# y split into its two f16 parts and turned by transposing DMA; a third bank for context; z turned ahead of the residual wait

**Profile.** One profiled execution on the slowest core, in us unless ns is written; L12 is line 12 of the kernel. 1 busy time (PEld: TensorE's weight loads), 2 busy tenths in 40 slices (PEclk: granted clock), 3 DMA queues, 4 the chain that ended last, 5 costly groups with the idle time before them and its releaser, 6 DMA issues.

```text
span 1360.6 us, 30547 instructions
## 1 busy us (share of the span) xinstructions
PE 1139.8 (84%) x8568; PEld 682.5 (50%) x8569; DVE 760.0 (56%) x1992; ACT 659.9 (49%) x1231; POOL 577.2 (42%) x587
## 2 busy tenths in 40 slices
PE   4999889988899898999840787999998887888885
PEld 2555445454454544545310554555565565666663
DVE  4567657667576675765878312222224556565665
ACT  4867557475574655747432221222223544545544
POOL 5144582754727547375386121222221323223234
PEclk9999999999999898999975788999998989898897
DMA  7134362643725527063596576666556666566672
GB/s 248 63 78 109 94 156 78 158 139 81 170 79 156 140 71 172 16 164 79 171 257 241 126 196 173 156 153 142 147 136 139 175 170 170 163 167 170 171 178 70
DMA packets 298962, 194.67 MB, mean 143 GB/s; under 512 B 246380, under 2 KB 250476, under 8 KB 298736
## 3 DMA queue, kind: packets, MB, share of 16 engines
q1 hardware_dynamic: 277424, 125.77, 39.0%
q0 software_dynamic: 21440, 67.66, 14.8%
HBM read 62.99 MB, written 80.04 MB: 105 GB/s over the span
## 4 chain that ended last, share of the span: by engine, by line
SPq 31%; issue 20%; POOL 16%; PE 14%; DVE 11%; ACT 4%; DMA 3%; DVEq 1%; POOLq 0%; ACTq 0%
SPq L422 12%; SPq L407 11%; POOL slot_lists L520 10%; PE s_ps L1211 7%; PE c_ps L1231 5%; SPq L431 4%; POOL x L545 3%; POOL rstd_c L513 2%; SPq L439 2%; DMA zT<-z 1%; DMA sT<-slot_lists 1%; PE h_ps L1323 1%; POOL rstd_z L513 1%; PE s_ps L1217 1%; DVE st_c L793 1%
## 5 line engine op out<-in xcount | busy, mean ns | idle before, releaser
L1323 PE MATMUL h_ps<-sT,w_hi 128*128 128x128 f16 x2240 | 286.0, 239 | 98.4 <-DMA sT<-slot_lists 96.5
L1323 PE MATMUL h_ps<-sT,w_lo 128*128 128x128 f16 x1120 | 259.0, 236 | 0.0
L1323 PEld LDWEIGHTS h_ps<-sT,w_hi 128*128 x2240 | 156.7, 106 | 165.6 <-issue 116.9
L1231 PE MATMUL c_ps<-y_hi,p_hi 128*128 128x512 f16 x512 | 196.9, 385 | 35.6 <-ACT ctxn L615 35.6
L740 ACT ACTIVATE h<-h_ps,b_col 128x128 f32<-128x128 f32 x280 | 80.0, 368 | 242.3 <-PE h_ps L1323 242.2
L1231 PE MATMUL c_ps<-y_lo,p_hi 128*128 128x512 f16 x512 | 196.8, 384 | 0.0
L1231 PE MATMUL c_ps<-y_hi,p_lo 128*128 128x512 f16 x512 | 196.6, 384 | 0.0
L1109 DVE TENSOR_TENSOR h_lo<-h,h_hi 128x512 f16<-128x512 f32 x70 | 48.5, 693 | 250.1 <-ACT h_hi L747 250.1
L520 POOL DMA_INDIRECT slot_lists<-z,slot x128 | 144.7, 1131 | 44.8 <-issue 33.3
L566 POOL DMA_INDIRECT lower_sum<-yo,zin x70 | 69.0, 985 | 213.3 <-DVE yo L1116 202.7
L615 ACT ACTIVATE ctxn<-c_ps,off_c,rstd_c 128x512 f32<-128x512 f32 x64 | 49.8, 777 | 203.3 <-DVE off_c L802 203.3
(11 more groups left out here) (171 smaller groups left out, 2153.2 us busy)
## 6 DMA issues: line engine op xcount, KB each, us to landing
yl<-lower_sum SPq DMA_DIRECT2D x70, 256.0 KB, 2.8
xres<-in_L_attn_x SPq DMA_DIRECT2D x64, 256.0 KB, 2.7
y<-in_L_attn_x SPq DMA_DIRECT2D x7, 2048.0 KB, 8.3
stage<-in_L_ffn_w SPq DMA_DIRECT2D x16, 512.0 KB, 6.0
slot_lists<-pad SPq DMA_DIRECT2D x21, 260.0 KB, 2.8
lower_sum<-pad SPq DMA_DIRECT2D x14, 256.0 KB, 6.5
sT<-slot_lists SPq DMA_TRANSPOSE x140
zin<-slot_lists SPq DMA_DIRECT2D x140, 4.0 KB, 1.7
```

The lines of the kernel that those rows point to most:

```text
L1231: last = pe.matmul(c_ps[t % 2][:, :], l[:, j, rows], r[:, j, :], start=(j == 0 and i == 0), stop=(j == T - 1 and i == 2))
L1323: last = pe.matmul(h_ps[c % 2][:, rows], l, sT[:, c % 6, s, kk, :], start=(k == 0 and i == 0), stop=(k == KD - 1 and i == 2))
```

**Starting point.**

- time, median of 3 runs: 1364.21 us (1360.72 to 1369.19)
- the profiled execution: 1362.52 us, span 1360.6 us
- granted clock of TensorE, mean: 0.937
- busy: TensorE, VectorE, ScalarE, GpSimd: 1139.8, 760.0, 659.9, 577.2 us
- packets of the core's 16 DMA engines: 298962, 194.67 MB, 246380 of them under 512 B

**Reference program.**

```python
B, S, D = 8, 1024, 512            # x: (B, S, D) float32
def layernorm(x): m = mean(x); v = var(x); return (x - m) / sqrt(v + 1e-5)

y = layernorm(x)
scores = einsum('bid,bjd->bij', y, y)
attn = softmax(scores, axis=1)
context = einsum('bij,bjd->bid', attn, y)
x = x + layernorm(context)

z = layernorm(x)
gates = softmax(z @ gate_w)       # 8 experts, the 2 best of each token
h = gelu(einsum('nd,edh->enh', z, w1) + b1)           # H = 256
ye = einsum('enh,ehd->end', h, w2) + b2
out = einsum('end,ne,n->nd', ye, chosen, sum_of_the_two_gates)
x = x + layernorm(out)
```

**Change tried.** y is split before it is turned: ScalarE writes the high f16 part into the first half of a row of y16, VectorE the low part into the second half (before: ScalarE from PSUM, VectorE from PSUM, and a second split of the unturned y by ScalarE and GpSimd). One transposing DMA a tile then turns both parts into yT. TensorE's turns of y are gone, and with them their PSUM bank, which becomes a third bank for the context. The y tiles of the next batch are made earlier in the context phase (Y_AHEAD). On SyncE, the turn of z for a tile is issued ahead of the wait for the residual sum, not behind it. The writes of the padding rows at the start are issued behind the first batch's turns, and the first batch's y_high runs between its norms.

```diff
             y = sb("y", [P, 2, T, D], F32, a)
-            yT_hi = sb("yT_hi", [P, KD, S], F16, a)
-            yT_lo = sb("yT_lo", [P, KD, S], F16, a)
+            yT = sb("yT", [P, 2 * KD, S], F16, a)
             above = [sb(f"above{j}", [P, S - P * (j + 1)], F32, a) for j in range(T - 1)]
             p32 = sb("p32", [P, 3, S], F32, a)
-            y_hi = sb("y_hi", [P, 2, T, D], F16, a)
-            y_lo = sb("y_lo", [P, T, D], F16, a)
...
+            y16 = sb("y16", [P, 2, T, 2 * D], F16, a)
             p_hi = sb("p_hi", [P, T, S], F16, a)
...
             s_ps = [bank(f"s_ps{i}", a, (P, S)) for i in range(2)]
-            c_ps = [bank(f"c_ps{i}", a) for i in range(2)]
-            t_ps = bank("t_ps", a)
+            c_ps = [bank(f"c_ps{i}", a) for i in range(3)]
             z_ps = bank("z_ps", a)
...
-            yt_ps = [t_ps[:, :], s_ps[1][:, HALF:S]]
...
-        Y_AHEAD = {2: (0, 1), 3: (2,), 4: (3,), 5: (4,), 6: (5,), 7: (6, 7)}
...
+        Y_AHEAD = {1: (0, 1), 2: (2, 3), 3: (4, 5), 4: (6,), 5: (7,)}
...
-            sp.wait_ge(consts, NCONST)
-            for n in range(SPARE):
-                at = PADS + n * HT
-                sp.dma_start(lists[at:at + HT, :], pad[:, :]).then_inc(zero_out, 16)
-                sp.dma_start(lower[at - UPPER:at - UPPER + HT, :], pad[:, 0:D]).then_inc(zero_out, 16)
...
+            def turn_y(q, par, t):
+                sp.wait_ge(ylo_done, T * q + t + 1)
+                sp.nop(nofuse=True)
+                if t == 0 and not is_first(q):
+                    sp.wait_ge(s_done, T * q)
+                    sp.nop(nofuse=True)
+                sp.dma_start_transpose(yT[:, :, t * P:(t + 1) * P], y16[:, par, t, :]).then_inc(yT_in, 16)
...
-                    sp.wait_ge(yT_done, T * (b + 1))
                     sp.wait_ge(ylo_done, T * (b + 1))
...
                             load_weights(i)
+                    if not last:
+                        for u in Y_AHEAD.get(t, ()):
+                            turn_y(b + 1, 1 - par, u)
+                    if t >= 2:
+                        turn_z(b, par, t - 2)
                     sp.wait_ge(x1_done, m + 1)
...
                                      ).then_inc(xres_in[t % 2], 16)
-                    if t >= 2:
-                        turn_z(b, par, t - 2)
+            for t in range(T):
+                turn_y(0, 0, t)
+            sp.wait_ge(consts, NCONST)
+            for n in range(SPARE):
+                at = PADS + n * HT
+                sp.dma_start(lists[at:at + HT, :], pad[:, :]).then_inc(zero_out, 16)
+                sp.dma_start(lower[at - UPPER:at - UPPER + HT, :], pad[:, 0:D]).then_inc(zero_out, 16)
             batches(sp, batch)
...
             def batch(b, h, par):
-                for j in range(T):
-                    if not is_first(b):
-                        pool.wait_ge(pv_done, T * b)
-                    pool.wait_ge(yhi_done, T * b + j + 1)
-                    pool.tensor_tensor(y_lo[:, j, :], y[:, par, j, :], y_hi[:, par, j, :], ALU.subtract).then_inc(ylo_done, 1)
                 if not is_last(b):
...
                 act.wait_ge(y_done, T * q + t + 1)
-                act.activation(y_hi[:, par, t, :], y[:, par, t, :], ACT.Copy).then_inc(yhi_done, 1)
...
-            def yT_high(q, t):
-                act.wait_ge(yT_done, T * q + t + 1)
-                act.activation(yT_hi[:, :, t * P:(t + 1) * P], yt_ps[t % 2].rearrange("p (k c) -> p k c", k=KD),
-                               ACT.Copy).then_inc(yT_hi_done, 1)
+                if t == 0 and (not isinstance(q, int) or q >= 2):
+                    act.wait_ge(pv_done, T * (q - 1))
+                act.activation(y16[:, par, t, 0:D], y[:, par, t, :], ACT.Copy).then_inc(yhi_done, 1)
...
                 act.wait_ge(c_off, T * b + t + 1)
-                act.activation(ctxn[:, t % 2, :], c_ps[t % 2][:, :], ACT.Identity, bias=off_c[:, t:t + 1],
+                act.activation(ctxn[:, t % 2, :], c_ps[t % 3][:, :], ACT.Identity, bias=off_c[:, t:t + 1],
                                scale=rstd_c[:, t:t + 1]).then_inc(ctxn_done, 1)
...
                 for t in range(1, T + 1):
-                    if not is_last(b):
-                        for u in Y_AHEAD.get(t, ()):
-                            yT_high(b + 1, u)
                     if is_last(b):
...
                             norm_x(b + 1, 1 - par, t - 1 + AHEAD)
-                        y_high(b + 1, 1 - par, t - 1)
+                        for u in Y_AHEAD.get(t, ()):
+                            y_high(b + 1, 1 - par, u)
                     elif t == T - 1:
...
             act.activation(gate_hl[:, :, 0, :], gate[:, :, :], ACT.Copy, scale=WSCALE).then_inc(gate_hi_done, 1)
-            for t in range(3):
-                norm_x(0, 0, t)
+            norm_x(0, 0, 0)
             for t in range(T):
-                yT_high(0, t)
-                if t + 3 < T:
-                    norm_x(0, 0, t + 3)
-            for t in range(T):
+                if t + 1 < T:
+                    norm_x(0, 0, t + 1)
                 y_high(0, 0, t)
...
-            def yT_low(q, t):
-                dve.wait_ge(yT_hi_done, T * q + t + 1)
-                cols = slice(t * P, (t + 1) * P)
-                dve.tensor_tensor(yT_lo[:, :, cols], yt_ps[t % 2].rearrange("p (k c) -> p k c", k=KD),
-                                  yT_hi[:, :, cols], ALU.subtract).then_inc(yT_lo_done, 1)
+            def y_low(q, par, t):
+                dve.wait_ge(yhi_done, T * q + t + 1)
+                dve.tensor_tensor(y16[:, par, t, D:2 * D], y[:, par, t, :], y16[:, par, t, 0:D], ALU.subtract).then_inc(ylo_done, 1)
...
-                stats(c_ps[t % 2][:, :], st_c, mv_c, var_c, off_c, rstd_c, EPS * PSCALE * PSCALE,
+                stats(c_ps[t % 3][:, :], st_c, mv_c, var_c, off_c, rstd_c, EPS * PSCALE * PSCALE,
                       (c_stats, c_mv, c_var), t, m)
...
                     if not is_last(b):
-                        for u in Y_AHEAD.get(t, ()):
-                            yT_low(b + 1, u)
+                        for u in Y_AHEAD.get(t - 1, ()):
+                            y_low(b + 1, 1 - par, u)
                     if t >= 3:
...
             for t in range(T):
-                yT_low(0, t)
+                y_low(0, 0, t)
             dve.wait_ge(consts, NCONST)
...
         def _(pe):
-            def transpose_y(q, par, t):
-                n = T * q + t
-                pe.wait_ge(y_done, n + 1)
-                if t % 2 and not is_first(q):
-                    pe.wait_ge(exp_done, T * q)
-                if not isinstance(n, int) or n >= 2:
-                    pe.wait_ge(yT_lo_done, n - 1)
-                for k in range(KD):
-                    last = pe.transpose(yt_ps[t % 2][:, k * P:(k + 1) * P], y[:, par, t, k * P:(k + 1) * P], ident[:, :])
-                last.then_inc(yT_done, 1)
...
                 if j == 0:
-                    pe.wait_ge(yT_lo_done, T * (b + 1))
+                    pe.wait_ge(yT_in, 16 * T * (b + 1))
                 if not isinstance(n, int) or n >= 2:
...
                     for k in range(KD):
-                        for i, (l, r) in enumerate(((yT_hi, yT_hi), (yT_hi, yT_lo), (yT_lo, yT_hi))):
-                            last = pe.matmul(row[:, lo:hi], l[:, k, mine], r[:, k, lo:hi],
+                        for i, (l, r) in enumerate(((k, k), (k, KD + k), (KD + k, k))):
+                            last = pe.matmul(row[:, lo:hi], yT[:, l, mine], yT[:, r, lo:hi],
                                              start=(k == 0 and i == 0), stop=(k == KD - 1 and i == 2))
...
                 m = T * b + t
-                if 0 in js and (not isinstance(m, int) or m >= 2):
-                    pe.wait_ge(ctxn_done, m - 1)
+                if 0 in js and (t >= 3 or not is_first(b)):
...
+                    pe.wait_ge(ctxn_done, m - 2 if t >= 3 else T * b + (t - 1, t - 1, -2)[t])
                 rows = slice(t * P, (t + 1) * P)
...
                         pe.wait_ge(plo_done, T * b + j + 1)
-                        pe.wait_ge(ylo_done, T * b + j + 1)
-                    for i, (l, r) in enumerate(((p_hi, y_hi[:, par]), (p_hi, y_lo), (p_lo, y_hi[:, par]))):
-                        last = pe.matmul(c_ps[t % 2][:, :], l[:, j, rows], r[:, j, :],
+                    for i, (l, r) in enumerate(((p_hi, 0), (p_hi, D), (p_lo, 0))):
+                        last = pe.matmul(c_ps[t % 3][:, :], l[:, j, rows], y16[:, par, j, r:r + D],
                                          start=(j == 0 and i == 0), stop=(j == T - 1 and i == 2))
...
                 for t in range(2, T):
-                    if not is_last(b):
-                        for u in Y_AHEAD[t]:
-                            transpose_y(b + 1, 1 - par, u)
                     context(b, par, t, range(T // 2))
...
             pe.wait_ge(gate_lo_done, 1)
-            for t in range(T):
-                transpose_y(0, 0, t)
             batches(pe, batch)
```

(2 more changed lines are left out.)

**Estimate beforehand.** TensorE was taken to carry most of the attention part, with GpSimd's scatters setting the pace behind the slots; 1364 - 28 (seven batches) + 6 (first batch) = 1342 us, range 1320 to 1360.

**Outcome.** The edit cost 1.1% of the run time.

The changed kernel takes 1378.3 us (median of five runs, 1376.98 to 1380.53) against 1364.13 us before (five runs, 1360.72 to 1369.19): a ratio of 1.0111, with a 95% interval of 1.0089 to 1.0133. It is slower by 1.1%. (A ratio here is formed from all runs of the two kernels, so it can differ by about 0.1% from the quotient of the two medians.) The profiled execution took 1380.53 us, its span is 1378.8 us, and the mean granted clock of TensorE went from 0.937 to 0.921.

A forecast was written before the change was run, and what follows sets the result against it.

The forecast's parts named there:

- 28 us over seven batches: Context phase ahead of the slots: 1.8 us third tile, 1.6 fourth, some 0.6 ScalarE copies; 4 us a batch saved.
- 1.8 us of turns and bank wait at the third context tile: TensorE at the third context tile: two turns and a bank wait, 224.67 to 226.43 us, counted as saved each batch.
- 1.6 us for the turn and its wait at the fourth: TensorE at the fourth context tile, ahead of the slots: 1.6 us a batch counted as saved.
- The change takes nothing from those scatters: GpSimd's 16 scatters with residual adds, 242.38 to 275.8 us: turns and bank waits inside are hidden, no saving there.
- The 0.6 us a batch for ScalarE's lost copies: ScalarE loses eight copies out of PSUM: some 0.6 us a batch saved.
- the 6 us charged for it: First batch: scores start near 30 us instead of 25.67; with a colder TensorE, 6 us added.
- The mechanism of the prediction: Attention part: TensorE carries most of it, so removing turns and bank waits ahead of the slots saves time.
- The third bank was counted as a gain: TensorE's context bank waits, some 3.5 us a batch (25 us in seven batches), taken away; not all counted.
- The transposing transfers share queues: DMA queues: 64 added transfers make scatters or residual rows 4 us later a batch; about 1370 us; slower 0.07.
- Issuing the turn of z earlier: Turn of z: may return 1 or 2 us of logits waits; left out of the sum.

The follow-up runs named there:

- the control: Against the kernel whose zero low part reads one operand from an idle PSUM score bank: same operation, both operands in SBUF; 1378.09 us, ratio 1.011 to before the change.

**Why the prediction was wrong.**

The measured change is 1378.3 us against 1364.13, a loss of 1.1%; a gain of 22 us was forecast. The main cause of the loss, shown by a pair of kernels, is that the subtraction that makes y's low part now reads both its operands from SBUF, beside a GpSimd that sets the pace. Two kernels leave the low part out and write zeros in its place with a VectorE operation of the same shape. With one operand read from PSUM the kernel took 1366.0 us (ratio to before 1.0036, interval 1.0014 to 1.0058); with that same operation and both operands in SBUF 1378.09 us (1.011, 1.0073 to 1.0147), as the changed kernel. The mean of a scatter went 1083 ns before, 1132 changed, 1086 with the operand in PSUM, 1131 in the control; GpSimd's power for z 540, 649, 539 and 648 ns. VectorE takes 0.69 us for its operation in every case.

The Trainium skill has a rule for this, in "SBUF — State Buffer", section "Who interferes with whom": a VectorE instruction with two SBUF inputs contends with a GpSimd instruction that reads SBUF, one with at most one SBUF input outside the two-port modes does not. By that rule, the traces agree: 0.99 us for the power beside the one, 0.54 beside the other.

Point by point:

- "28 us over seven batches": the step that failed. It took 1.8 us of turns and bank wait at the third context tile of a batch, and 1.6 us for the turn and its wait at the fourth, to lie on the path, because they stand ahead of the point where the router of the batch before has given the slots, from which on GpSimd's scatters set the pace. They do stand ahead of it, but TensorE was not the limit even there. In the kernel before VectorE runs from the end of the first context tile at 223.57 us to the slots at 241.6 with no gap over 0.65 us, and takes the second tile, done at 224.7, at 228.2 and the third, done near 231.7, at 235.6. So reads the chain of waits of that stretch, which holds VectorE's lines almost alone:

```profile
223.57 0.71 DVE st_c L793
...
228.24 0.62 DVE st_c L793
...
235.71 0.61 DVE st_c L793
...
241.52 0.08 DVE slot L960
```

  Turning every tile twice on TensorE, some 25 us more of its stream, cost 4.8 us (ratio 1.0035) in all, and the stretch from the first context tile to the slots stayed at 15.8 us a batch. That adding work cost nothing there does not by itself prove that taking it away brings nothing; but with the turns gone, the third bank in and one operand in PSUM that stretch was 16.4 us (a fourth subtraction in it), not shorter than the 15.8 of before.
- That the scatter stretch is bound by GpSimd and hides TensorE's savings was right. "The change takes nothing from those scatters" was right too, but it was read as leaving them alone: it added 49 ns to each on average (12 of 96 scatters ran beside y's subtraction and took 1.29 to 1.33 us, where one takes 0.96 alone), and 0.45 us to a power ahead of the slots.
- The move of the low part was counted only as copies that ScalarE loses; nothing was put down for VectorE. Four subtractions of 0.69 us stand ahead of the slots and not three. With one operand in PSUM, 0.6 of the 1.15 us by which context to slots grew stay (16.38 us against 15.77); that they are the fourth subtraction fits its size and was not tested by itself.
- The 0.6 us a batch for ScalarE's lost copies measured 0.51, from the end of the scatters to the next exponential, but for another reason: in the chain before, one f16 copy of 0.61 us by ScalarE (y_hi) stood right ahead of the exponential, and in the chain after it does not. No copy out of PSUM lay there.
- The first batch's later start was sized well: scores near 30 us were forecast, measured 30.7 against 25.7 before. But the 6 us charged for it came back: the second batch's first exponential is at 108.1 us in both kernels. The first batch has no scatters, and TensorE does set its pace: from its first exponential to that of the second batch it is 73.2 us before, 68.7 changed, 71.0 changed with two banks, and 75.9 in the kernel before with each turn doubled. The mechanism of the prediction holds in this batch alone.
- The third bank was counted as a gain and costs about half a per cent: with two banks again and all else changed the kernel took 1369.43 us (ratio 1.0057, 1.0032 to 1.0082). TensorE ran ahead only to stand still in one piece, up to 6.9 us at the head of the next batch, and the granted clock was 0.51 (the lower level, 1.2 GHz) in the 7 us behind a wait of 5.40 us. The first score rows are on the path and ran at that clock: twelve matmuls in 4.07 us and not 2.75. Over the first 7 us of six batches the mean granted clock was 0.61, and 0.92 with two banks; from the first exponential to the first context tile it took 31.87 us a batch, and 30.67 with two banks. "TensorE: Matmul & The Clock Gate" of the Trainium skill, Part 1, states that an idle array falls to 1.2 GHz; by that, the trace agrees. The other part of the bank's cost, 0.7 us a batch in the scatter stretch, goes with a scatter mean of 1090 ns and not 1132: nine scatters fewer of 96 take 1.29 us or more, seven of them beside the subtraction for z, which reads both operands from SBUF too. The third bank's order of work puts more scatters beside it; no run moved that by itself.
- "The transposing transfers share queues" was named as the strongest way to the other side, with 1370 us. The side was right and the reason wrong: with 56 of the 64 transfers left out the kernel took 1375.94 us, ratio 1.0118 (1.0078 to 1.0158), a scatter still 1130 ns.
- Issuing the turn of z earlier was to return 1 or 2 us of waits and was left out of the sum. TensorE's waits for z's turns went the other way, from 11.3 to 25.0 us in six batches. With the turns of y left out they were 5.2 us and the kernel as slow, so they lie off the path. The earlier issue was not undone by itself.

What stays open: the two effects, operand and bank, each bring the attention part back, to 753.9 and 753.7 us from 765.3, so they are not two separate sums to be added; a kernel with both was not run. And the expert part, which no edit touches, took 607.0 us before and 613.5 after, but 606.8 to 614.2 among all profiled kernels; the 11.7 us of the attention part do not make up all of the 14.2 us between the medians, and where the other 2 or 3 come from is not shown. The pair with zeros in the place of the low part shows what the operand's place costs; a correct kernel that takes the subtraction from PSUM without TensorE's turns was not built.

**What to carry to other kernels.**

Before counting a saving on the busiest engine, look whether its consumers find its results waiting: here TensorE was busy 90% of the time over six batches (477.57 of 530 us) and on the path in the score rows, but off it in the context phase, where its work was taken away. A kernel that doubles the suspected work shows it: look at the stretch, not only at the whole time. When an elementwise operation is moved from PSUM to SBUF, its own time may not change at all and its neighbour's does: look at what GpSimd does beside it. A deeper buffer behind an engine that is not the limit can turn many short waits into a long one, and here the clock was lost after that wait, on the path.

**What the runs showed that had not been expected.**

- A VectorE operation of 0.69 us with both operands in SBUF holds up GpSimd's beside it: a power of one column takes 0.99 us and not 0.54, and 12 of 18 indirect scatters beside it 1.29 to 1.33 and not 0.96. The same operation with one operand in PSUM does neither (18 of 18 scatters at 0.96). It goes both ways: VectorE's small offset, 0.16 us alone, takes 1.22 us while GpSimd's residual add runs, and both end together.
- A TensorE wait of 5.40 us was followed by 7 us at a granted clock of 0.51; behind a wait of 2.06 us the clock was at 0.50 for about 3 us and then full.
- 56 transposing transfers more or fewer (313964 packets under 512 B against 256620) and a DMA share of 0.60 or 0.45 changed no stretch of the batch by more than 0.11 us.
